# Transposing an expert tile's input on TensorE instead of in the load's DMA

## The diff under test

The load becomes a plain one, rows onto partitions, into a new buffer `xr` (two tiles). TensorE transposes a tile in 8 blocks of 128 x 128 into a new PSUM tile `pt` (`turned` on TensorE), and VectorE copies it from PSUM to `xT` in one instruction of 1,024 fp16 elements per partition (`turned` on VectorE). TensorE does this for tile j + 2 between `first` of tile j + 1 and `second` of tile j; VectorE does its copy between the splitting of tile j + 1 and the output of tile j. A load for tile j + 4 is issued once tile j + 2 is transposed; four loads are issued ahead of the loop instead of two.

```diff
--- before.py
+++ after.py
@@ -1780,13 +1780,15 @@
                 used_to += n
                 return zh[:, used_to - n:used_to]
 
+            xr = half(2 * 2 * 2 * D).rearrange("p (b a n) -> p b a n", b=2, a=2)
             xT = half(2 * 2 * DC * ROWS).rearrange("p (b h c n) -> p b h c n", b=2, h=2, c=DC)
             hh = half(2 * NH * 2 * ROWS).rearrange("p (b m h n) -> p b m h n", b=2, m=NH, h=2)
             ys_ready = sem("ys_ready")
+            pt = self.ps(ctx, T + "pt", [P, 2, 1024], F16)
             ph = self.ps(ctx, T + "ph", [P, 4, 512])
             py = self.ps(ctx, T + "py", [P, 2, 512])
-            b2_in, h_done, act_done, hi_done, lo_done, y_done, y_taken = (
-                sem(n) for n in ("b2_in", "h_done", "act_done", "thi_done", "tlo_done", "y_done", "y_taken"))
+            b2_in, tr_done, xT_ready, h_done, act_done, hi_done, lo_done, y_done, y_taken = (
+                sem(n) for n in ("b2_in", "ttr_done", "xT_ready", "h_done", "act_done", "thi_done", "tlo_done", "y_done", "y_taken"))
             x_in = [sem(f"x_in{i}") for i in range(2)]
             y_out = [sem(f"y_out{i}") for i in range(2)]
             G = NH // 2
@@ -1798,32 +1800,45 @@
                         sp.sem_inc(y_out[par], 16)
 
                     def load(j, par):
-                        sp.dma_start_transpose(xT[:, par, :, :, :].rearrange("p h c n -> p (h c) n"), self.xs_d[layer][bass.ds(j * ROWS, ROWS), :]).then_inc(x_in[par], 16)
+                        sp.dma_start(xr[:, par, :, :], self.xs_d[layer][bass.ds(j * ROWS, ROWS), :].rearrange("(a p) n -> p a n", p=P)).then_inc(x_in[par], 16)
 
                     def turn(j, par, more):
                         if more:
 
-                            sp.wait_ge(h_done, NH * (j + 1))
-                            load(j + 2, par)
+                            sp.wait_ge(tr_done, j + 3)
+                            load(j + 4, par)
                         sp.wait_ge(y_taken, 2 * j + 4)
                         sp.dma_start(self.ys_d[bass.ds(j * ROWS, ROWS), :].rearrange("(a p) n -> p a n", p=P), y[:, par, :, :]).then_inc(y_out[par], 16)
 
-                    for j in range(2):
+                    for j in range(4):
+                        if j >= 2:
+                            sp.wait_ge(tr_done, j - 1)
                         load(j, j % 2)
-                    with sp.Fori(0, (XT - 2) // 2) as r:
+                    with sp.Fori(0, (XT - 4) // 2) as r:
                         for par in range(2):
                             turn(2 * r + par, par, True)
-                    for j in range((XT - 2) // 2 * 2, XT):
-                        turn(j, j % 2, j + 2 < XT)
+                    for j in range((XT - 4) // 2 * 2, XT):
+                        turn(j, j % 2, j + 4 < XT)
                     for par in range(2):
                         sp.wait_ge(y_out[par], 16 * len(range(par, XT, 2)) + 16)
 
                 @block.tensor
                 def _(pe):
-                    def first(j, par, n_in):
+                    def turned(j, par, n_in):
+
+                        pe.wait_ge(x_in[par], n_in)
+
+                        for hl in range(2):
+                            for c in range(DC):
+                                for a in range(2):
+                                    o = ((hl * DC + c) * 2 + a) * P
+                                    tr = nc.tensor.transpose(pt[:, par, o:o + P], xr[:, par, a, hl * D + c * P:hl * D + (c + 1) * P], self.ident_h[:, :])
+                        tr.then_inc(tr_done, 1)
+
+                    def first(j, par):
 
                         e = nc.tensor.value_load(self.owner[0:1, bass.ds(j, 1)], min_val=0, max_val=EXPERTS - 1)
-                        pe.wait_ge(x_in[par], n_in)
+                        pe.wait_ge(xT_ready, j + 1)
                         for m in range(NH):
                             g, q = m // 2, m % 2
                             if q == 0:
@@ -1849,15 +1864,20 @@
                                                           self.w2[:, bass.ds(e, 1), m, wp, :].rearrange("p a n -> p (a n)"), start=(m == 0 and i == 0), stop=(m == NH - 1 and i == 2))
                             mm.then_inc(y_done, 1)
 
-                    first(0, 0, 16)
+                    turned(0, 0, 16)
+                    turned(1, 1, 16)
+                    first(0, 0)
                     with pe.Fori(0, (XT - 2) // 2) as r:
                         for par in range(2):
                             j = 2 * r + par
-                            first(j + 1, 1 - par, 16 * (r + par) + 16)
+                            first(j + 1, 1 - par)
+                            turned(j + 2, par, 16 * r + 32)
                             second(j, par)
                     for j in range((XT - 2) // 2 * 2, XT):
                         if j + 1 < XT:
-                            first(j + 1, (j + 1) % 2, 16 * ((j + 1) // 2) + 16)
+                            first(j + 1, (j + 1) % 2)
+                        if j + 2 < XT:
+                            turned(j + 2, j % 2, 16 * (j // 2) + 32)
                         second(j, j % 2)
 
                 @block.scalar
@@ -1902,6 +1922,10 @@
                                 src = ys[:, a, :]
                             nc.vector.tensor_tensor(y[:, par, a, :], src, b2[:, bass.ds(e, 1), :].rearrange("p a n -> p (a n)"), ALU.add).then_inc(y_taken, 1)
 
+                    def turned(j, par):
+                        dve.wait_ge(tr_done, j + 1)
+                        nc.vector.tensor_copy(xT[:, par, :, :, :].rearrange("p h c n -> p (h c n)"), pt[:, par, :]).then_inc(xT_ready, 1)
+
                     def tile(j, par):
                         for g in range(G):
                             dve.wait_ge(act_done, NH * j + 2 * g + 2 + 8)
@@ -1910,14 +1934,19 @@
                             dve.wait_ge(hi_done, G * j + g + 1)
                             nc.vector.tensor_tensor(lo, hf[:, g % 2, :, :], hi, ALU.subtract).then_inc(lo_done, 1)
 
+                    turned(0, 0)
+                    turned(1, 1)
                     tile(0, 0)
                     with dve.Fori(0, (XT - 2) // 2) as r:
                         for par in range(2):
                             tile(2 * r + par + 1, 1 - par)
+                            turned(2 * r + par + 2, par)
                             out(2 * r + par, par, 16 * r + 16)
                     for j in range((XT - 2) // 2 * 2, XT):
                         if j + 1 < XT:
                             tile(j + 1, (j + 1) % 2)
+                        if j + 2 < XT:
+                            turned(j + 2, j % 2)
                         out(j, j % 2, 16 * (j // 2) + 16)
 
     def moe_combine(self, layer):
```

## The program it belongs to

```python
_, top_idx = jax.lax.top_k(gates, 2)
for i in range(E):                      # E = 8
    mask = jnp.any(top_idx == i, axis=1)
    h = xm @ W1.T + b1[i]               # 256 -> 1024
    h = h * jax.nn.sigmoid(h)
    out = out + mask * (h @ W2.T + b2[i])
```

```python
hid = jax.nn.gelu(jnp.einsum('bth,ehf->btef', z, W1) + b1, approximate=False)
outs = jnp.einsum('btef,efh->bteh', hid, W2) + b2
mixed = jnp.sum(outs * w[..., None], axis=2)
```

## The kernel as it stood

| | |
|---|---|
| median of 3 runs | 2536.61 us (2529.36 to 2538.71) |
| the profiled execution | 2529.36 us, span 2527.5 us |
| mean granted TensorE clock | 0.831 |
| TensorE matmul busy | 1869.9 us, 74% |
| TensorE weight load busy | 1206.0 us, 48% |
| VectorE busy | 1515.0 us, 60% |
| ScalarE busy | 1109.6 us, 44% |
| matmuls of `first` (line L1834) | 2808, 323.5 us busy |
| matmuls of `second` (line L1848) | 2808, 319.4 us busy |
| transposing loads (line L1801) | 78, 3.2 us from issue to landing (median) |

### One profiled run, no edit

How to read it: one execution, slowest core, us unless ns; L and a number is a source line. 1 busy time by engine, 2 the same in 40 slices (tenths; PEclk the granted TensorE clock), 3 DMA queues, 4 the chain that set the end, 5 groups by cost and what they waited for, 6 DMA issues and landing times. The chain is left out here.

```text
span 2527.5 us, 49312 instructions
## 1 busy us (share of the span) xinstructions
PE 1869.9 (74%) x14380; PEld 1206.0 (48%) x14381; DVE 1515.0 (60%) x3125; ACT 1109.6 (44%) x2280; POOL 776.6 (31%) x954
## 2 busy tenths in 40 slices
PE   5996898845879999991197899999997240099940
PEld 2773344544768888881054223333325230077730
DVE  3654566474545555554486888878845774055546
ACT  2653456443544444440154267666763442034310
POOL 1444778224810000006466022212210234500036
PEclk8997899855679999995599699999988555599975
DMA  4335453023732211125234322222100115333354
GB/s 140 113 109 164 137 147 102 16 84 121 245 90 50 50 50 50 50 46 161 88 125 150 89 68 78 77 65 78 45 2 20 42 50 178 115 87 91 91 176 144
DMA packets 256146, 239.11 MB, mean 95 GB/s; under 512 B 106820, under 2 KB 215652, under 8 KB 255492
## 3 DMA queue, kind: packets, MB, share of 16 engines
q1 hardware_dynamic: 237988, 183.16, 24.4%
q0 software_dynamic: 17696, 54.02, 6.3%
q10 hardware_dynamic: 320, 0.16, 0.0%
HBM read 112.45 MB, written 103.84 MB: 86 GB/s over the span
## 5 line engine op out<-in xcount | busy, mean ns | idle before, releaser
L876 DVE TENSOR_REDUCE a_mx<-a_pmx 128x1 f32<-128x512 f32 (+2 forms) x960 | 494.7, 574 | 170.5 <-PE a_pmx L809 129.4
L964 ACT ACTIVATE a_probs<-a_pst 128x512 f32<-128x512 f32 (+3 forms) x928 | 421.4, 525 | 239.5 <-PE a_pst L824 238.7
L1834 PE MATMUL m_ph<-m_zh,m_w 128*128 128x256 f16 x2808 | 323.5, 275 | 123.9 <-DMA m_zh<-xs_d 123.2
L1834 PEld LDWEIGHTS m_ph<-m_zh,m_w 128*128 x2808 | 273.2, 98 | 165.8 <-issue 130.2
L1957 POOL DMA_INDIRECT m_got<-m_ys_d,m_slot x128 | 127.7, 998 | 726.6 <-issue 725.7
L1848 PE MATMUL m_py<-m_w,m_zh 128*128 x2808 | 319.4, 273 | 7.9 <-issue 6.5
L1848 PEld LDWEIGHTS m_py<-m_w,m_zh 128*128 128x128 f16 x2808 | 269.6, 98 | 51.0 <-issue 17.8
L910 POOL TENSOR_SCALAR_AFFINE_SELECT a_probs<-a_probs 128x512 f32<-128x512 f32 x256 | 162.6, 635 | 313.2 <-ACT a_probs L964 311.9
L836 PE MATMUL a_pacc<-a_probs,a_V 128*32 128x128 f32 (+5 forms) x2688 | 247.8, 442 | 6.9 <-POOL a_probs L912 4.4
L824 PE MATMUL a_pst<-a_Qs,a_Ks 50*128 50x192 f16 (+5 forms) x1344 | 213.7, 303 | 49.4 <-ACT a_probs L964 24.4
L1909 DVE CAST m_zh<-x_res 128x512 f16<-128x512 f32 x234 | 99.6, 426 | 244.9 <-ACT x_res L1879 133.8
(11 more groups left out here) (205 smaller groups left out, 2782.3 us busy)
## 6 DMA issues: line engine op xcount, KB each, us to landing
xs_d<-a_zero POOLq DMA_DIRECT2D x26, 768.0 KB, 4.3
m_ys_d<-x_res SPq DMA_DIRECT2D x78, 256.0 KB, 2.2
v_d<-p_vt SPq DMA_DIRECT2D x16, 1024.0 KB, 4.5
parts_d<-p_part SPq DMA_DIRECT2D x64, 256.0 KB, 2.6
a_V<-v_d SPq DMA_DIRECT2D x32, 512.0 KB, 3.9
a_Qs<-parts_d SPq DMA_DIRECT2D x192, 64.0 KB, 2.2
a_Ks<-parts_d SPq DMA_DIRECT2D x192, 64.0 KB, 2.2
x_d<-x_res SPq DMA_DIRECT2D x8, 1024.0 KB, 7.1
```

The source lines that it names most:

```text
L876: nc.vector.tensor_reduce(mx[:, par % 2, part, hs[0]:hs[0] + len(hs), i], src, AX.X, ALU.max, negate=True).then_inc(m_done, 1)
L964: nc.scalar.activation(probs[:, (hg * NV + v) % NPB, h:h + per, q0:q1], src, ACT.Exp, scale=HD ** -0.5 / QK_SCALE ** 2).then_inc(exp_done, 1)
L1834: mm = nc.tensor.matmul(ph[:, (G * par + g) % 4, q * ROWS:(q + 1) * ROWS], self.w1[:, bass.ds(e, 1), c, wp, m * P:(m + 1) * P].rearrange(" ...
```

## Expected

The prediction took TensorE to bound layer 0 (plus 17 to 31 us) and latency through VectorE's copy to bound layer 1 (plus 20 to 39 us), starts about even. Sum plus 37 to 70 us: 2588 us, range 2556 to 2616.

## Measured

Slower: a run takes 1.6% more time than it did.

| | before | after |
|---|---|---|
| median | 2534.82 us | 2575.54 us |
| range, 4 runs each | 2529.36 to 2538.71 | 2571.13 to 2583.00 |
| ratio, 95% interval | | 1.0161 [1.0132, 1.0190] |
| profiled execution, span | 2527.5 us | 2569.3 us |
| layer 0, start of first to start of last product matmul | 734.0 to 1144.9: 410.9 us | 742.9 to 1169.5: 426.6 us |

The kernel is slower by 1.6%, 41 us. Of the 41.8 us between the two spans, 15.7 lie in layer 0, 21.2 in layer 1 and 0.9 + 3.2 in the two starts. The rest of the program is the same work; there the two traces differ by +8.0 us ahead of the first load of layer 0 and by -7.2 us between the layers, which nearly cancel.

The account below looks back on a forecast made before the run.

Parts of the forecast that it names:

- The prediction's 37 to 70 us: Whole program: the predicted added time, summed over layer 0, layer 1 and the stage starts.
- in layer 0 the transposing load is hidden and its removal frees nothing: Layer 0: TensorE waits for a transposing load once, at the start (11.6 us); later loads are hidden, so removal frees nothing.
- TensorE is the bound of layer 0, and 8 transposes cost 17 to 31 us: Layer 0, TensorE busy throughout: 8 added transposes cost 0.43 to 0.78 us per tile, 17 to 31 us.
- in layer 1 the next first product will wait for the copy behind the splitting: Layer 1: VectorE copies the next tile's transposes only behind this tile's splitting; the next first product waits, plus 20 to 39 us.
- The forecast for layer 1: Layer 1: tiles of 6.3 to 6.8 us on average against 5.8, plus 20 to 39 us.
- The chains: Layer 1, product, splitting and copy: 5.7 to 6.2 us per tile, 6.8 to 7.3 us with ScalarE's table load.
- the copy takes 0.7 to 1.2 us: VectorE's copy of 1,024 elements out of PSUM: estimated at 0.7 to 1.2 us.
- the starts come out even: Start of each stage: a plain load some 2 us sooner, but two sets of transposes and two copies follow; about even.
- the 2 us that it was to land sooner: Start of each stage: the plain load may land some 2 us sooner than the transposing one.
- The strongest way to the other side: Layer 1 issue gaps go with the transposing DMAs (-23 us), transposes hide in waits: about 2521 us; faster given 0.08.
- 8 us that it drew from no row: The plus 8 us in the faster case's sum, 2536 - 23 + 8 = 2521 us.
- The other half of it: Faster case: the added TensorE transposes hide in waits.

## Review

### Why the prediction was right, and where its reasons were off

The change made the kernel 41 us slower, and the main cause has two halves, one in each layer. In layer 0 TensorE bounds the stage, and 8 transposes per tile are added to it: 15.7 us. In layer 1 VectorE's copy of the transposed tile stands behind the splitting of the tile in hand, and every second first product (TensorE's product with W1) waits for it: with copy and transposes put one product earlier and nothing else changed, layer 1 fell from 247.4 to 226.8 us and the program from 2575.5 to 2552.6 us. The two starts add 4 us.

- **Predicted: 2588 us, range 2556 to 2616, slower.** Measured 2575.5 us: right in direction and inside the range, 12 us under the middle. The prediction's 37 to 70 us compare with 41.
- **Predicted: in layer 0 the transposing load is hidden and its removal frees nothing.** Right. The kernel before with a plain load in its place took 411.1 us in layer 0, against 410.9.
- **Predicted: TensorE is the bound of layer 0, and 8 transposes cost 17 to 31 us.** Right in mechanism, at the lower end in size. Transposes alone, added to the kernel before with nobody waiting for them, cost 16.0 us in 36 tiles, 0.0556 us each: half of a 256-column matmul (0.054), not the 0.098 us that a weight load shows as its duration. Durations in this pipelined stream are not its spacing: a transpose shows 219 ns and starts 56 ns after the one before it. The Trainium skill, "TensorE: Matmul & The Clock Gate", section "Back-to-back issue gap", has both 134 cycles at 2.4 GHz (56 ns) for an isolated 128-column matmul and about 81 ns in a stream of weight loads and matmuls; this stream, at a granted clock of 1.00, runs at the first.
- **Predicted: in layer 1 the next first product will wait for the copy behind the splitting.** Right, and shown both ways: the trace has 19 such waits of up to 1.0 us, and moving the copy ahead removes 20.6 us. The forecast for layer 1 was plus 20 to 39 us, the measured plus 21.2. The chains from a first product over its splitting and the copy to the next one were foreseen as 5.7 to 6.2 us and, in the tiles with ScalarE's table load, 6.8 to 7.3 us; the first products stand 5.86 and 6.90 us apart. The wait was foreseen in every tile, and it is plain only in every second: the 6.90 us come of it, the 5.86 us say little for it, since with plain load and transposes but no copy at all a tile took 5.69 us. That they fit the foreseen chain is in part luck. The splitting ended 5.03 and 6.06 us after the product's start, as foreseen (5.0 and 6.1); the sum left out 0.24 us between the end of the copy and the start of the product, and the copy was 0.27 us shorter than the middle of its estimate, so that the two errors offset each other.
- **Estimated: the copy takes 0.7 to 1.2 us.** It takes 0.68 us for 1,024 fp16 elements, while VectorE's fp32 subtraction of 512 elements takes 0.69 us; that is one reason why layer 1 came out at the lower end. The Trainium skill, "VectorE: DVE Perf Modes", section "Why PSUM operands drop a tier", says that a PSUM source leaves up to the doubled rate for 16-bit data and the single one for fp32; the trace agrees for the copy.
- **Predicted: the starts come out even.** Missed. From first load to first product they took 6.7 and 8.8 us, against 5.8 and 5.6. Both sets of transposes and the first of the two copies stand ahead of the first product (in layer 1 transposes from 2224.17, copies from 2225.32, product at 2226.16 us: 2.0 us), and the plain load did not make it up. No row stood behind the 2 us that it was to land sooner: with the plain load alone the first product came 5.3 us after the issue in both layers, 0.3 to 0.5 us sooner than before. In layer 1 of the changed kernel it took 6.8 us to the first transpose; why so long is not shown. Part of the late start comes back inside the measured length of layer 1: its very first product took 4.7 us before and 3.2 us after. In both kernels the stage begins at a granted clock of 0.50, the lower level (before from 2205.5 to 2209 us, after from 2224.1 to 2227 us), but after the change the transposes and the copy took 2.0 us of that stretch before the first product began.
- **The strongest way to the other side: the transposing loads cause the gaps of layer 1, and they go with them (-23 us).** Wrong in its cause. With a plain load and no transposes layer 1 lost only 4.4 us, and the gaps ahead of the second products (those with W2) stayed (19.8 us in 38 tiles). Its sum also added 8 us that it drew from no row. The other half of it did come true, that the transposes hide in waits: added alone to the kernel before, they lengthened layer 1 by 1.7 us, not 16, and the gaps shrank to 3.4 us in 12 tiles. The prediction's sum took layer 1 from its chain and so did not count TensorE's share twice; had the copy been in time, layer 1 would have stayed as it was (226.8 against 226.2 us, measured).

What fills the gap ahead of a second product, the one with W2, is not shown. TensorE's sequencer loads the tile's expert number there, 0.30 us (the load of `owner` in the trace), and it is likely that the transposes, which need no such number, run while it does. That is argued; no run took the number's load away. It can't be the load alone: in layer 0 the same number is loaded between products that are twice as long, and they follow each other without a gap, 5.24 us apart, which is 48 matmuls of 0.109 us.

### What to carry to other kernels

When work moves from a DMA to the engines, price it twice: as occupancy, on the engine that bounds the stage (layer 0: 16 us for transposes that nobody waited for), and as latency, by what stands ahead of it in the queue of the engine that finishes it (layer 1: 20.6 us for a copy of 0.68 us that stood behind 2.2 us of other work). Here the second was had back by issuing it one step earlier; the first was not (15.5 us in layer 0), and it is the main part of why the kernel with the copy moved forward is still 0.65% slower than the one with the transposing load.

### What the runs showed of the hardware

- The transposing load of 256 KB landed 3.2 us after its issue and a plain one 2.7 to 2.8 us, and in a stage where the load is prefetched by a tile the difference was worth nothing (layer 0) or about 4 us in 226 (layer 1). I had thought it might carry up to 23 us.
- TensorE work put into a stage that looked 95% busy was almost free: layer 1 took 16 us of transposes for 1.7 us of time. The busy time counts 47.5 of 50 us, but the 416 matmuls in it, 0.109 us apart, make 45.3 us; the busy time hid nearly half of the slack.
- In layer 1 of the changed kernel the product that reads a copied tile started 0.23 to 0.30 us after the copy's end, in 35 tiles running.
